# Order of the border loads and of twelve second-GEMM steps in an eight-core attention and BitLinear FFN kernel

**Trace summary.** How to read it: one execution, slowest core, us unless ns; L and a number is a source line. 1 busy time by engine, 2 the same in 40 slices (tenths; PEclk the granted TensorE clock), 3 DMA queues, 4 the chain that set the end, 5 groups by cost and what they waited for, 6 DMA issues and landing times.

```text
span 1984.4 us, 28255 instructions; the slowest of 8 cores (1976.9 to 1984.4 us)
## 1 busy us (share of the span) xinstructions
PE 1848.0 (93%) x8836; PEld 836.4 (42%) x8836; DVE 1384.4 (70%) x2029; ACT 1040.9 (52%) x1410; POOL 584.2 (29%) x607
## 2 busy tenths in 40 slices
PE   6999999999999999996974999999999999999998
PEld 2444444444444444443521444444444444444443
DVE  2238474656668576774597787888978888788892
ACT  4426364542506052340453766948578495775951
POOL 4001100101010110101350652817438173561820
PEclk9999999999999999997996999999999999999999
DMA  9984848463644555568001001111110111101012
GB/s 140 172 199 121 225 132 202 147 173 114 162 144 142 135 155 132 159 165 228 7 27 48 22 22 64 40 46 43 43 64 22 43 43 53 54 22 64 22 43 85
DMA packets 108101, 194.88 MB, mean 98 GB/s; under 512 B 20912, under 2 KB 49584, under 8 KB 106928
## 3 DMA queue, kind: packets, MB, share of 16 engines
q1 hardware_dynamic: 90416, 125.95, 21.4%
q0 software_dynamic: 17536, 67.12, 14.2%
HBM read 167.87 MB, written 50.33 MB: 110 GB/s over the span
## 4 chain that ended last, share of the span: by engine, by line
PE 52%; DVE 15%; ACT 9%; issue 9%; another core or an unknown queue 6%; POOL 3%; DMA 3%; SPq 2%; DVEq 0%; POOLq 0%; ACTq 0%
PE pA L495 17%; PE pB L883 17%; PE pA L811 11%; PE pB L662 5%; DVE X L710 4%; ACT X L688 3%; DVE X L672 2%; DVE Z L744 2%; ACT R L739 2%; POOL R L721 2%; SPq L595 2%; ACT Z L700 1%; ACT R L695 1%; DMA w2T_sc<-X 1%
## 5 line engine op out<-in xcount | busy, mean ns | idle before, releaser
L662 PE MATMUL pB<-xT_sb,R 128*128 128x512 bf16 x2048 | 487.3, 383 | 47.4 <-DVE X L672 47.3
L811 PE MATMUL pA<-R 128*128 128x512 fp8e4 x2048 | 484.7, 383 | 4.6 <-ACT R L800 4.6
L883 PE MATMUL pB<-xT_sb,R 128*128 128x512 bf16 x2048 | 449.2, 380 | 23.8 <-DMA R<-kT 18.7
L495 PE MATMUL pA<-R 128*128 128x512 bf16 x1984 | 443.8, 381 | 1.2 <-DVE Z L410 0.8
L721 POOL TENSOR_TENSOR R<-X,R 128x512 f32<-128x512 f32 x240 | 316.0, 1319 | 352.2 <-DVE X L710 314.8
L662 PEld LDWEIGHTS pB<-xT_sb,R 128*128 128x128 fp8e4 x2048 | 196.9, 98 | 304.7 <-issue 82.2
L883 PEld LDWEIGHTS pB<-xT_sb,R 128*128 128x128 bf16 x2048 | 198.2, 98 | 266.1 <-issue 34.5
L891 ACT ACTIVATE R<-pB 128x512 bf16<-128x512 f32 x256 | 151.8, 593 | 301.4 <-PE pB L883 300.8
L811 PEld LDWEIGHTS pA<-R 128*128 128x128 bf16 x2048 | 201.5, 98 | 255.0 <-issue 21.4
L495 PEld LDWEIGHTS pA<-R 128*128 128x128 bf16 x1984 | 194.2, 99 | 234.7 <-issue 8.4
L688 ACT ACTIVATE X<-X,cwb_sb 128x512 f32<-128x512 f32 x256 | 205.7, 804 | 139.6 <-DVE X L672 135.0
(11 more groups left out here) (97 smaller groups left out, 1045.9 us busy)
## 6 DMA issues: line engine op xcount, KB each, us to landing
X<-w1T SPq DMA_DIRECT2D x128, 256.0 KB, 4.0
X<-w2T SPq DMA_DIRECT2D x128, 256.0 KB, 3.6
Z<-x POOLq DMA_DIRECT2D x32, 512.0 KB, 4.6
y_sc<-Z POOLq DMA_DIRECT2D x32, 512.0 KB, 4.3
Z<-y_sc SPq DMA_DIRECT2D x32, 512.0 KB, 3.2
out<-Z SPq DMA_DIRECT2D x32, 512.0 KB, 2.6
xT_sb<-xT POOLq DMA_DIRECT2D x8, 1024.0 KB, 12.0
R<-kT POOLq DMA_DIRECT2D x16, 512.0 KB, 36.9
```

The source lines that it names most:

```text
L495: O("tensor", lambda t: t.matmul(dst, g_sb[:, k * TA + 128 * tt:k * TA + 128 * (tt + 1)], V_sb[:, k * D + dw * h:k * D + dw * (h + 1)], st ...
L662: O("tensor", lambda t, c=c, j=j, lo=lo: t.matmul(pB[:, lo:lo + TA], W1T[:, j * H + 128 * c:j * H + 128 * (c + 1)], yqTw[:, j * TA:(j + 1) ...
L811: O("tensor", lambda t, k=k, h=h, tt=tt, pr=pr: t.matmul(pA[:, 1024 * pr + 512 * h:1024 * pr + 512 * (h + 1)], hq[:, TA * k + 128 * tt:TA ...
L883: O("tensor", lambda t, ss=ss, j=j, lo=lo: t.matmul(pB[:, lo:lo + TA], KT[:, kcol(ss, j):kcol(ss, j) + 128], xT_sb[:, j * TA:(j + 1) * TA] ...
```

**Starting point.**

| what | value |
| --- | --- |
| median of 3 runs | 2020.63 us |
| lowest and highest run | 1984.99 and 2096.0 us |
| the profiled execution | 1985.92 us, span 1984.4 us |
| PE / DVE / ACT / POOL busy, share of the span | 93% / 70% / 52% / 29% |
| chain that ended last, by engine | PE 52%, DVE 15%, ACT 9%, issue 9% |
| 893 to 911 us: PE busy, granted clock, DMA | 16.08 of 18 us, 0.91, 269 GB/s |
| 911 to 942 us: PE busy, granted clock, DMA | 16.38 of 31 us, 0.74, 209 GB/s |
| 942 to 995 us: PE busy, DVE busy, granted clock | 53.00, 29.34 of 53 us, 0.96 |
| 995 to 1040 us: PE busy, DVE busy, granted clock | 30.23, 40.95 of 45 us, 0.92 |
| 1040 to 1075 us: PE busy, DVE busy, granted clock | 8.75, 26.82 of 35 us, 0.58 |
| 1092 to 1230 us: PE busy, DVE busy, granted clock | 131.10, 111.95 of 138 us, 0.99 |

**Reference program.**

```python
scores = jnp.einsum('bld,sd->bls', inputs, key_param_tokens)        # S = 4096
g = jax.nn.gelu(scores, approximate=False)
w = g / jnp.linalg.norm(g, axis=-1, keepdims=True) * jnp.sqrt(4096.)
attn = jnp.einsum('bls,sv->blv', w, value_param_tokens)
y = _layernorm(inputs + attn)

def act_quant(x):      # per token, 8 bit
    scale = 127.0 / jnp.clip(jnp.max(jnp.abs(x), axis=-1, keepdims=True), 1e-05)
    return jnp.clip(jnp.round(x * scale), -128, 127) / scale
def weight_quant(w):   # per tensor, -1, 0 or 1
    scale = 1.0 / jnp.clip(jnp.mean(jnp.abs(w)), 1e-05)
    return jnp.clip(jnp.round(w * scale), -1, 1) / scale

h = einsum('bsd,hd->bsh', act_quant(y), weight_quant(w1))           # H = 4096
h = silu(depthwise_conv1d(h, conv_w, conv_b))    # 3 taps along the tokens, padding 1
f = einsum('bsh,dh->bsd', act_quant(h), weight_quant(w2))
out = _layernorm(y + f)
```

**Change tried.** The loads of border tokens 1 to 6 are issued right after the two halves of the first weights. The last border load (7) and then the 4 MB load of the second weights are issued in `borders_setup`. The border products and corrections of window 0 come one chunk later. At the end of every later window 40 steps of the second GEMM stand ahead of the transposes in place of 36, 9 in place of 8 ahead of `finals_c`, 10 in place of 12 behind it, and what is left (4 in place of 7) after two of the four `quant` calls.

```diff
+    def load_border(b):
+        O("sync", lambda s: s.dma_start(
+            out=yqh[:].rearrange("p (j e) -> p j e", j=d8)[:, :, 2 * b - 2:2 * b],
+            in_=yqT_sc.rearrange("(j p) t -> p j t", p=128)[:, :, TA * b - 1:TA * b + 1]),
+            W(yqT_st[nT * b]), "qh", 16)
+
     def load_ffn():
...
             in_=w1s[:, :, H // 2 * q:H // 2 * (q + 1)]), w_free, ("qw1", "qw1b")[q], 16)
             for q in range(2)]
-        got["w2"] = O("sync", lambda s: s.dma_start(
-            out=W2T[:].rearrange("p (c d) -> p c d", c=h32),
-            in_=w2T_sc.rearrange("(c p) d -> p c d", p=128)), w_free, "qw2", 16)
+        for b in range(1, nW - 1):
+            load_border(b)
...
     def borders_setup():
-        for b in range(1, nW):
-            O("sync", lambda s, b=b: s.dma_start(
-                out=yqh[:].rearrange("p (j e) -> p j e", j=d8)[:, :, 2 * b - 2:2 * b],
-                in_=yqT_sc.rearrange("(j p) t -> p j t", p=128)[:, :, TA * b - 1:TA * b + 1]),
-                W(yqT_st[nT * b]), "qh", 16)
+        load_border(nW - 1)
         got["yqh"] = sc.cur("qh")
+        got["w2"] = O("sync", lambda s: s.dma_start(
+            out=W2T[:].rearrange("p (c d) -> p c d", c=h32),
+            in_=w2T_sc.rearrange("(c p) d -> p c d", p=128)),
+            W(last["xT"], wst["qfree"][0], wst["qfree"][1]), "qw2", 16)
...
     def handover(c):
-        if c in (2, 5, 8, 11):
-            border_mm((c - 2) // 3)
-            if c == 2:
+        if c in (3, 6, 9, 12):
+            border_mm((c - 3) // 3)
+            if c == 3:
                 border_scales()
-        if c in (3, 6, 9, 12):
-            border_corr((c - 3) // 3)
+        if c in (4, 7, 10, 13):
+            border_corr((c - 4) // 3)
...
         max_ok = sc.cur("ve")
         step_due(2)
-        take(mm, 36)
+        take(mm, 40)
         d_ok = finals_b(w1, max_ok)
-        take(mm, 8)
+        take(mm, 9)
         finals_c(w1, d_ok)
         step_due(2)
-        take(mm, 12)
+        take(mm, 10)
         quant(w1, 0, 0)
```

**After the run.** The edit saved 1.4% of the run time.

The kernel after took 1956.41 us as the median of 4 runs (1955.88 to 1958.1); the kernel before had 1984.99 us as its lowest time. The ratio of after to before is 0.9857 with a 95% interval of 0.9833 to 0.9881, so 28 us (24 to 33) were saved. Executions that ran longer for reasons outside the program are left out of the ratios (2020.63 and 2096.0 us of the four of the kernel before, and 2149.71, 2158.87 and 2163.91 us of the eleven of the kernel with filling matmuls further down), so the median of 2020.63 us must not be set against 1956.41 us.

A forecast was written before the change was run, and what follows sets the result against it. TensorE was taken to bound window 0's start (border loads) and later windows' ends (joined maxima), with VectorE limiting what passes there. 9.6 + 1.5 + 4 = 15 us off 1985.9 gives 1971 us, range 1957 to 1998 us.

The forecast's parts named there:

- The part at the start: Start of window 0: border loads ahead of the second weights save TensorE's 9.6 us wait, plus 1.5 us from the clock.
- the part at the window ends: Ends of the 7 later windows: four steps moved into TensorE's wait save at most 12.3 us, of which 4 us counted.
- The border tokens queue behind the 4 MB of second weights: Start of window 0: first border load held 22.95 us at issue, TensorE stands 9.6 us; reordering removes the 9.6 us.
- 1.5 us of clock: Start of window 0: the granted clock of 0.74 in that stretch should rise, worth 1.5 us.
- the 926 us forecast: Start of window 0: the seventh border load follows its tile's store and lands near 926 us, before its product needs it.
- The 2.7 us for each issue: Start of window 0: at roughly 2.7 us per issue, six border loads are issued by about 913 us.
- The second weights landed about 7 us later on the mean, not 15: After the reordered border loads: second weights land some 15 us later, long before their first use at 1075 us.
- The gain is passed on through the end of window 0: Window 0: VectorE is only half busy behind the border wait (29.34 of 53 us), so the 9.6 us gain is passed on.
- Four steps ahead of the transposes: Later windows' ends: 8 matmuls, 1.75 us, fill the wait for joined maxima; at most 12.3 us, a third passed, 4 us.
- The ninth step puts the quantizations 0.4 us later: Later windows' ends: the ninth step delays VectorE's quantizations by 0.4 us, a reason to pass only a third.
- The strongest way to the other side: Later scales hold VectorE 0.4 us in 7 windows, delayed border corrections hold window 0's end; gain eaten, near 1990 us.

**Why the prediction was right in direction and half the size.**

Forecast were 15 us saved, 1971 us; measured were 28 us (24 to 33), a median of 1956.41 us, 0.6 us below the lower end of the range of 1957 to 1998 us. That it would be faster and within 2% held, at a ratio of 0.9857. The part at the start was sized well (9.6 + 1.5 us forecast, 12.3 us measured); the part at the window ends was forecast at 4 us and gave 18.5 us.

**Main cause of the measured gain.** Two stretches in which TensorE stood idle were taken away, and in both what came behind waited for TensorE, so the whole length was gained, and a little clock with it. The larger one is at the window ends, where TensorE waits for the joined row maxima before it transposes them: with only the second GEMM's steps (two matmuls each) placed 40, 9 and 10 in place of 36, 8 and 12, the kernel took 1967.76 us beside 1986.38 us, ratio 0.9907 (0.9893 to 0.9922), 18.5 us. The smaller one is the wait for the border tokens: with the border part alone it took 1974.76 us, ratio 0.9938 (0.9922 to 0.9955), 12.3 us.

**The border tokens queue behind the 4 MB of second weights: right.** The prediction priced the wait at 9.6 us, of the slowest core, plus 1.5 us of clock. The mean wait over the cores was 7.9 us, and the stretch from window 0's first chunk to its transposes fell by 9.6 us on the mean, so some 1.7 us came on top. Outside its waits TensorE spent 2.6 us less there (103.7 to 101.1 us), and its other waits grew by 0.9 us. I put the 2.6 us down to the clock: on core 0 before, the granted clock was 0.62 from 942 to 948 us, right behind the wait, where eight matmuls took 3.36 us from their start to that of the next group in place of 1.73 us. With only the order of the loads changed no core waited any more and one run took 1972.49 us beside 1983.9 us; with only the products put one chunk later a mean wait of 4.5 us stayed and the run took 1982.44 us. The Trainium skill, "DMA: Bandwidth & Descriptors", section "Queues, rings and completion order", says that a DMA engine consumes the descriptors of one ring in ring order. The trace agrees as far as landings show it: of the border loads, 4 KB each, the first landed at 933.2 us, within a microsecond of the 4 MB ahead of them (issued at 896.1 us, landed at 933.9 us), the others behind, the last near 940 us on the slowest core; once they went first, all seven were issued by 918.4 us and landed by 924.9 us, near the 926 us forecast. The 2.7 us for each issue did not hold (they took 8.87, 4.85, 3.36, 1.50, 0.54 and 1.39 us, so that six were issued by 916.0 us and not 913 us), but nothing hung on it. The second weights landed about 7 us later on the mean, not 15, which cost nothing.

**The gain is passed on through the end of window 0: right.** VectorE is nearly always busy in the crowded end (40.95 of 45 us from 995 to 1040 us before, 42.77 of 45 us from 984 to 1029 us after), which could have eaten the gain. It did not: with the border part alone the stretch up to the transposes still fell by 9.6 us, since VectorE's work there starts earlier with TensorE's.

**Four steps ahead of the transposes, "I let a third of it through, 4 us": the step that failed.** The prediction had found that VectorE comes out of its quantizations only 0.19 us before TensorE's first chunk of the next window, took VectorE for nearly as late as TensorE, and cut the possible 12.3 us to a third. One chunk further on it would have seen the contrary: ahead of the second chunk VectorE stood for 3.30 us and ahead of the fourth for 3.33 us, each time for TensorE. The chain that ended last, from 1185 to 1225 us before, says the same:

```profile
by line: PE pA L811 67.9%; PE pB L662 25.9%; PE pD L561 2.1%; PE pD L757 1.6%; DVE X L672 1.5%; issue 0.9%; DVE nmr L852 0.5%; DVEq L92 0.1%
```

It is TensorE for 97.5% of that stretch. Being late for the first chunk costs nothing where the wait at the second is longer than what is gained (3.30 us before, 1.42 us of it left after). With the number of steps raised by one from window to window, every step moved took 0.43 us off the period (from one window's transposes to the next), which is its whole duration; the same sum at full pass-through is 7 x 1.73 = 12.1 us. With the steps alone moved, and the ninth step and the clock (both below) in it, the kernel gained 18.5 us in place of the 4 us.

**The ninth step puts the quantizations 0.4 us later: half wrong.** In windows without a slow clock the scale matmul, which spreads the quantization scales over the partitions, came 4.35 us behind the transposes in place of 4.13 us, 0.22 us later. But that step filled a short wait of TensorE and brought the next window about 0.26 us nearer. The period of windows without a slow clock fell from 119.8 to 117.8 us, and 1.73 + 0.26 us account for it.

**A term that the prediction left out: the clock behind the 2 us waits.** On each core of before TensorE ran slow behind two of the seven waits at the ends of windows 1 to 7: on core 0 the granted clock was 0.67 from 1185.50 to 1190.60 us, part of it at the 1.2 GHz level, and 1.00 from 1306.70 to 1310.30 us behind an equal wait; 16 matmuls took 5.30 us in place of 3.62, and the window lasted 1.4 us longer. Call it a slow spell. After, with 0.2 to 0.6 us of wait left, no window has it. Two spells are 2.8 us. With the wait filled by eight matmuls whose result nobody uses, the spells were gone as well, the time from window 0's transposes to window 7's fell by 2.8 us on the mean of the cores, and the kernel took 1983.19 us beside 1986.38 us, ratio 0.9975 (0.9948 to 1.0002): the clock alone is a small part. The Trainium skill, "TensorE: Matmul & The Clock Gate", Part 1, names the two levels and says that the point of change varies from run to run because the monitor isn't tied to the kernel's start. The trace is in keeping with it in that behind equal waits of 2.06 us only some windows were slow, and not the same ones on every core; what decides which ones, no run here shows.

Added up on the mean of the cores: 10.1 us to the end of window 0 (0.5 us of it scatter ahead of the change); six periods of 2.0 us, two slow spells of 1.4 us and 0.7 us in the first period, 15.5 us; 2.1 us in the tail behind the last transposes. That is 27.7 of 27.8 us.

**The strongest way to the other side,** near 1990 us by later scales and crowded corrections, did not come about. The one trace of it is that window 0 takes 140.2 us with the border products one chunk later and 139.2 us with only the loads reordered; TensorE waits 1.0 us longer for VectorE there.

**What to carry to other kernels.**

Small loads that something waits for soon go ahead of a large one on the same queue; moving the consumer later buys at most its own shift (here 3.3 of 7.9 us of wait). When work is moved into an idle spot of one engine, look not only at the first hand-over behind it but at the next three or four, and at the chain that ended last: if the other engine waits there for longer than what is saved, the whole saving passes, as it did here. An idle spot of 2 us on TensorE may cost more than its length, through the clock behind it (here 1.4 us in two of seven).

**What was unexpected of the hardware.**

- A wait of 2.07 us on TensorE, with the engine busy on both sides, was followed by a spell at the 1.2 GHz level (0.33 us mean for 16 matmuls, in place of 0.23) in two of seven windows on all eight cores, at 1.4 us each time. Behind waits of 1.64 us and less at the ends of windows 1 to 7, none was seen (eight cores with one step more from window to window, and all eight cores of after); the shortest wait with one behind it was 1.92 us, on one core with only the loads reordered.
- Filling the wait with eight discarded matmuls cost at most 0.1 us in any window and took the slow spells away on all eight cores.
- Seven border loads of 4 KB each took 23.30 us to issue even with the 4 MB of second weights no longer ahead of them, while the 4 MB of first weights were still in transfer; the first of them took 8.87 us. The prediction had reckoned with 2.7 us each from two of the loads before; in that same queue the loads behind the first took 0.54 to 2.77 us. (The last of the seven also stood 1.9 us for the store of its tile.)
